# Attention in groups of four steps, with scores and maxima rotating over three places of PSUM

**Profiler page.** The page is one execution under the profiler, slowest core; times in us unless marked ns, Lnnn a source line. Parts: engine busy times, 40 slices in busy tenths (PEclk is TensorE's granted clock), DMA queues, the critical chain, the costliest instruction groups (busy, mean ns, idle before and its releaser), DMA issues.

```text
span 761.6 us, 9280 instructions; the slowest of 8 cores (756.6 to 761.6 us)
## 1 busy us (share of the span) xinstructions
PE 735.0 (97%) x3482; PEld 503.9 (66%) x3482; DVE 469.4 (62%) x526; ACT 327.6 (43%) x437; POOL 214.0 (28%) x145
## 2 busy tenths in 40 slices
PE   1899999999899999999999999999999999999998
PEld 0688888889555555555554688688888975555456
DVE  4865842026577887887877763874310566878682
ACT  0623533111455666556667520524321035655750
POOL 0122223000344444444444030150420023444500
PEclk9999999999999999999999999999999999999999
DMA  8288589756754666465625542177767389975622
GB/s 244 63 255 270 152 238 332 216 181 156 230 182 141 202 139 207 122 215 136 210 91 181 194 160 76 56 188 220 252 214 244 88 261 292 246 229 172 172 97 83
DMA packets 62237, 141.00 MB, mean 185 GB/s; under 512 B 10320, under 2 KB 28880, under 8 KB 60240
## 3 DMA queue, kind: packets, MB, share of 16 engines
q1 hardware_dynamic: 57584, 135.38, 58.8%
q0 software_dynamic: 2880, 4.87, 2.4%
q10 hardware_dynamic: 1728, 0.15, 0.2%
HBM read 105.47 MB, written 35.13 MB: 185 GB/s over the span
## 4 chain that ended last, share of the span: by engine, by line
PE 94%; DMA 3%; DVE 1%; issue 1%; SPq 0%; POOL 0%; ACT 0%; DVEq 0%; ACTq 0%; POOLq 0%
PE ps L724 17%; PE ps L652 15%; PE ps L654 15%; PE ps L653 15%; PE ps L692 10%; PE ps L711 9%; PE ps L714 9%; DMA R<-r_scratch 2%; PE ps L804 2%; DMA attn<-in_x 2%; PE ps L738 1%; PE ps L772 0%; PE ps L811 0%; DVE images L1285 0%; SPq L421 0%
## 5 line engine op out<-in xcount | busy, mean ns | idle before, releaser
L1136 DVE TENSOR_REDUCE nmax<-ps 128x1 f32<-128x1024 f32 x144 | 175.9, 1224 | 135.4 <-PE ps L692 135.2
L965 ACT ACTIVATE R_float<-ps 128x1024 f32<-128x1024 f32 x144 | 142.2, 1023 | 123.6 <-PE ps L714 123.5
L652 PE MATMUL ps<-R 128*128 128x512 f32 (+1 forms) x456 | 168.0, 368 | 2.3 <-DVE R L1292 2.3
L654 PE MATMUL ps<-R 128*128 128x512 f32 (+1 forms) x456 | 167.2, 367 | 0.0
L653 PE MATMUL ps<-R 128*128 128x512 f32 (+1 forms) x456 | 167.0, 366 | 0.0
L724 PE MATMUL ps<-R_float,images 128*64 128x512 f32 x576 | 139.0, 604 | 0.0
L652 PEld LDWEIGHTS ps<-R 128*128 128x128 f32 x456 | 85.7, 188 | 22.6 <-issue 7.8
L1425 POOL TENSOR_TENSOR accs<-accs,R_float 128x1024 f32<-128x1024 f32 x32 | 76.7, 2396 | 82.9 <-DVE accs L1155 82.9
L692 PE MATMUL ps<-Kmax,R 128*128 128x512 f32 x288 | 96.7, 418 | 0.0
L711 PE MATMUL ps<-R 128*128 128x512 f32 x288 | 92.7, 403 | 4.0 <-DMA R<-r_scratch 4.0
L653 PEld LDWEIGHTS ps<-R 128*128 128x128 f32 x456 | 85.7, 188 | 14.9
(11 more groups left out here) (74 smaller groups left out, 782.8 us busy)
## 6 DMA issues: line engine op xcount, KB each, us to landing
wraw<-in_wqkv SPq DMA_DIRECT2D x18, 768.0 KB, 7.7
R<-r_scratch SPq DMA_DIRECT2D x54, 256.0 KB, 4.6
k_scratch<-R SPq DMA_DIRECT2D x12, 1024.0 KB, 5.9
R<-k_scratch SPq DMA_DIRECT2D x24, 512.0 KB, 6.7
R<-q_scratch SPq DMA_DIRECT2D x18, 512.0 KB, 5.7
R<-q_scratch SPq DMA_DIRECT2D x32, 256.0 KB, 4.1
q_scratch<-R SPq DMA_DIRECT2D x12, 512.0 KB, 8.9
r_scratch<-R SPq DMA_DIRECT2D x24, 256.0 KB, 6.4
```

Source lines behind the costliest of these rows:

```text
L652: pe.matmul(out, a[0], b[0], start=first, stop=False)
L654: return pe.matmul(out, a[1], b[0], start=False, stop=last)
L965: act.activation(probs[u], D(u % 2), ACT.Exp, scale=SCALE).then_inc(probs_ready, 1)
L1136: dve.tensor_reduce(nmax[:, n % 2, j:j + 1], D(1) if spare and j % 2 else D(2), AX_X, ALU.max, negate=True).then_inc(max_taken, 1)
```

**Old kernel.**

- median of 3 runs: 765.8 us (765.69 to 787.59)
- the profiled execution's own time: 763.38 us
- its span, slowest core: 761.6 us (cores 756.6 to 761.6)
- granted TensorE clock: 0.998 to 1.0
- TensorE matmul busy: 735.0 us (97%), 3482 instructions
- VectorE busy: 469.4 us (62%)
- ScalarE busy: 327.6 us (43%)
- GpSimd busy: 214.0 us (28%)

**Reference program.**

```python
qkv = (x @ Wqkv).reshape(B, S, 3, 12, 64)          # layer 1 adds a bias; S = 32 * 32
rel_h = jnp.einsum('bhwc,hkc->bhwk', r_q, Rh)
rel_w = jnp.einsum('bhwc,wkc->bhwk', r_q, Rw)
bias = (rel_h[..., :, None] + rel_w[..., None, :]).reshape(B * 12, S, S)
scores = scale * jnp.einsum('bqc,bkc->bqk', q, k) + bias
attn = jax.nn.softmax(scores, axis=-1)
out = jnp.einsum('bqk,bkc->bqc', attn, v)
x = x + (out @ Wproj + bproj)                      # x entered attention through _gn
```

**Modification.** TensorE's work is issued in groups of four steps (the first pass of a layer begins with two groups of two). In a group the four scores and the four maxima go to three places of PSUM in a fixed order, and then the values of all four steps follow. The last two passes of a layer have no full maxima and use another order. The two accumulators of the exponentials' sums swap roles with each pass. In the ring, the tile that ScalarE copies from is the first instead of the last of a set, and the copies are chained. The orders on ScalarE, VectorE, GpSimd and of the DMA issues on SyncE are written out anew.

```diff
+GROUP = 4
+FULL_MAX, FULL_SCORE, BARE_SCORE = (2, 2, 1, 0), (0, 1, 0, 2), (0, 1, 2, 0)
+COPIES = ((0, 2), (0, 1), (2, 3))
+def groups_of(n):
+    return ((0, 2), (2, 2), (4, GROUP)) if n == 0 else ((0, GROUP), (4, GROUP))
+def acc_odd(l, n):
+    return accs[:, (PASSES[0] * l + n) % 2, :]
+def acc_even(l, n):
+    return accs[:, (PASSES[0] * l + n + 1) % 2, :]
 # TensorE
-            def two_steps(l, n, u):
-                max_ahead(l, n, u)
-                scores_ahead(l, n, u)
-                scores_ahead(l, n, u + 1)
-                max_ahead(l, n, u + 1)
+            def four_steps(l, n, u, taken_before, exps_before):
+                pe.wait_ge(probs_ready, exps_before)
+                if n == 0:
+                    pe.wait_ge(max_taken, taken_before)
+                max_ahead(l, n, u)
+                pe.wait_ge(max_taken, taken_before)
+                scores_ahead(l, n, u)
+                scores_ahead(l, n, u + 1)
+                pe.wait_ge(max_taken, taken_before + 1)
+                max_ahead(l, n, u + 1)
+                pe.wait_ge(probs_ready, exps_before + 1)
+                scores_ahead(l, n, u + 2)
+                pe.wait_ge(probs_ready, exps_before + 2)
+                max_ahead(l, n, u + 2)
+                pe.wait_ge(max_taken, taken_before + 2)
+                scores_ahead(l, n, u + 3)
+                pe.wait_ge(probs_ready, exps_before + 3)
+                max_ahead(l, n, u + 3)
+            def group(l, n, u, size):
 ...
                 if u == 0 and n > 0:
                     sums(l, n - 1)
-                values(l, n, u)
-                values(l, n, u + 1)
+                for v in range(u, u + size):
+                    values(l, n, v)
 # SyncE, the loads at the start of a layer's attention
+                sp.wait_ge(mt_done, 2 * CT * (l + 1))
+                load_q2(l, 1)
+                load_score_codes(1, range(1))
 ...
                 sp.wait_ge(v_dead, CT * l + 4)
+                load_channels(l, 1)
+                sp.wait_ge(max_done, steps_before(l, 1) + STEPS // 2)
+                load_km(3 if l == 0 else 5)
+                sp.wait_ge(bias_loaded[0][1], 16 * use_of(l, 0))
                 for i in range(2):
                     load_set_part(l, 1, i)
                 sp.wait_ge(v_dead, CT * (l + 1))
-                load_q2(l, 1)
-                load_score_codes(1)
+                load_score_codes(1, range(1, 2))
+                load_keys(1)
 # VectorE
+            def middle_pass(l, n):
+                max_ahead(l, n, 0)
+                max_ahead(l, n, 1)
+                turn_row(l, n + 1)
+                add(l, n, 3)
+                max_ahead(l, n, 2)
+                max_ahead(l, n, 3)
+                turn_sums(l, n - 1, QUARTER)
+                invert(l, n - 1, QUARTER)
+                add(l, n, 5)
+                max_ahead(l, n, 4)
+                dve.wait_ge(inverse_joined, joins_before(l, n))
+                spread_inverse(l, n - 1)
+                max_ahead(l, n, 5)
+                add(l, n, 7)
+                max_ahead(l, n, 6)
+                max_ahead(l, n, 7)
+                normalise(l, n - 1)
+                add_accumulators(l, n)
 # ScalarE
+            def middle_pass(l, n):
+                take_out(l, n - 1)
+                exps_ahead(l, n, 0)
+                exps_ahead(l, n, 1)
+                spread_max(l, n + 1)
+                exps_ahead(l, n, 2)
+                next_row(l, n + 1)
+                exps_ahead(l, n, 3)
+                join_inverse(l, n - 1)
+                for u in range(4, STEPS):
+                    exps_ahead(l, n, u)
+                copies_for(l, n + 2)
 # GpSimd, in each pass
+                        add_even(l, n, 2)
+                        add_even(l, n, 4)
+                        first_bias_rows(l, n + 1)
+                        add_even(l, n, 6)
```

More of the change, by code:

```diff
@@ L150, in w_slot, with score_pair, max_pair @@
     return {PAIR_CHUNKS[0]: "left", PAIR_CHUNKS[1]: "right", QKV_CHUNKS - 1: 0}.get(j, j % 2)
+def groups_of(n):
+    return ((0, 2), (2, 2), (4, GROUP)) if n == 0 else ((0, GROUP), (4, GROUP))
+def score_pair(l, n, u):
+    k = STEPS * n + u - AHEAD
+    if k < GROUP:
+        return u % 2
+    return (FULL_SCORE if k // STEPS + 2 < PASSES[l] else BARE_SCORE)[k % GROUP]
+def max_pair(l, n, j):
+    k = STEPS * (n - 2) + j + LATE
+    if k < 0:
+        return 1 if j % 2 else 2
+    if k < GROUP:
+        return 2
+    return FULL_MAX[k % GROUP]
 def after(engine, sem, value):
@@ L482, in load_max_codes, with load_score_codes @@
                 sp.dma_start(Km(c)[1:P:2, :].bitcast(F32), max_code_dram).then_inc(max_codes, 16)
-            def load_score_codes(i):
-                for e in range(2):
+            def load_score_codes(i, es=range(2)):
+                for e in es:
                     sp.dma_start(K1[i][e][1:P:2, :].bitcast(F32), score_code_dram).then_inc(score_codes[i], 16)
@@ L502, in load_channels, with during_pass @@
             def load_channels(l, n):
-                dst = ring.bitcast(F32)[CHANNELS, SET * (n % 2) + SET - 1, :]
+                dst = ring.bitcast(F32)[CHANNELS, SET * (n % 2), :]
                 sp.dma_start(dst, high_queries(l, n)).then_inc(channels_loaded, 16)
[L506 to L517, removed]
-                    load_km(2 * p + 1)
[L520 to L527, removed]
+            def during_pass(l, n):
+                p, g = place_of(l, n + 3)
+                if n + 3 < PASSES[l]:
+                    sp.wait_ge(max_done, steps_before(l, n + 2))
+                    load_qm(l, n + 3)
+                    if g == 0:
+                        load_km(2 * p)
+                if n + 2 < PASSES[l]:
+                    sp.wait_ge(sc_done, steps_before(l, n) + SET + 1)
+                    load_channels(l, n + 2)
+                if n + 3 < PASSES[l] and g == 0:
+                    sp.wait_ge(max_done, steps_before(l, n + 2) + STEPS // 2)
+                    load_km(2 * p + 1)
+                sp.wait_ge(sc_done, steps_before(l, n + 1))
+                if n + 2 < PASSES[l]:
+                    load_q2(l, n + 2)
+                p, g = place_of(l, n + 1)
                 keys = g == 0 and p + 1 < PAIRS
@@ L530, in during_pass @@
                     load_keys(p + 1)
-                if n > 0 and not last:
+                if n + 2 < PASSES[l]:
                     for i in range(2):
-                        load_set_part(l, n + 1, i)
+                        load_set_part(l, n + 2, i)
                 if keys and l == 0:
                     load_keys(p + 1)
-                next_max_ops(l, n + 3)
             def load_biases(l):
@@ L677, in token_group, with max_tile @@
                 return last
-            def max_tile(l, n, j, spare=False, start=False):
+            def max_tile(l, n, j):
                 p, e = place_of(l, n)[0], j // (STEPS // 2)
@@ L685, in max_tile @@
                     pe.wait_ge(km_loaded[c % 3], 16 * key_use(l, c))
-                if not (start and j < 2):
-                    after(pe, max_taken, steps_before(l, n) + j - (1 if spare else 0))
-                dst = D(1) if spare and j % 2 else D(2)
+                dst = D(max_pair(l, n, j))
                 for half in range(2):
@@ L708, in scores @@
                 ks = slice(u * P, (u + 1) * P)
+                dst = D(score_pair(l, n, u))
                 for e in range(2):
                     cols = slice(e * HALF, (e + 1) * HALF)
-                    pe.matmul(D(u % 2)[:, cols], K1[p % 2][e][:, ks], ring[:, SET * i + u % SET, cols], start=True, stop=False)
+                    pe.matmul(dst[:, cols], K1[p % 2][e][:, ks], ring[:, SET * i + u % SET, cols], start=True, stop=False)
                 for e in range(2):
                     cols = slice(e * HALF, (e + 1) * HALF)
-                    last = pe.matmul(D(u % 2)[:, cols], K2[p % 2][e][:, ks], Q2[i][:, cols], start=False, stop=True)
+                    last = pe.matmul(dst[:, cols], K2[p % 2][e][:, ks], Q2[i][:, cols], start=False, stop=True)
                 last.then_inc(sc_done, 1)
@@ L733, in sums @@
                     for e in range(2):
-                        done = pe.matmul(ps[own[e], 7, :], ones[:, :], acc[:, e * HALF:(e + 1) * HALF], start=True, stop=True,
+                        done = pe.matmul(ps[own[e], 7, :], ones[:, :], acc_odd(l, n)[:, e * HALF:(e + 1) * HALF], start=True, stop=True,
                                          tile_position=(0, HD * e))
@@ L746, in scores_ahead, with two_steps @@
                         pe.wait_ge(score_codes[1], 32 * (l + 1))
-                    scores(l, ahead, v)
+                    scores(l, ahead, v, guarded)
             def max_ahead(l, n, u):
-                of = n + (1 if u < LATE else 2)
-                if of < PASSES[l]:
-                    max_tile(l, of, (u - LATE) % STEPS)
-            def two_steps(l, n, u):
+                max_tile(l, n + (1 if u < LATE else 2), (u - LATE) % STEPS)
+            def two_steps(l, n, u, taken_before):
```

(162 more changed lines are left out.)

61 lines of the change are left out of this document (27 added, 34 removed).

**After the run.** The edit cost 2.5% of the run time.

The changed kernel takes 783.8 us, median of six runs (781.26 to 788.46), against 765.75 us before: a ratio of 1.025, 95% interval 1.021 to 1.029. It is slower. All ratios here leave out runs in which the cores of one die ran at a lower granted clock (787.59 and 810.25 us among the six of the kernel before), so they differ a little from the quotients of the medians.

The account below looks back on a forecast made before the run. The prediction took TensorE to bound attention, so only time between matmuls and stalls could be won. From 765.8 us it took 6.3 (turns) and 3.5 (bias-row waits), added 1.5 (key waiting): 757.5 us, 80% range 752 to 764.

Parts of the forecast that it names:

- I allow 1.5 us of new waiting: Layer 1's attention start: the second pass's keys now queue behind the ring loads, adding 1.5 us.
- the copies on ScalarE would stay hidden: Attention: ScalarE's copies, like the Pool additions, should stay hidden and add no time; no size given.
- The waits for bias rows at the two starts: Each layer's attention start: ring loads sent after bias rows win back 3.5 us of 4.0 waiting plus 1.6 at lower clock.
- The bound: Attention: TensorE sets the time, busy all 19.60 us of a pass-long stretch; VectorE, next busiest, works 16.09 us.
- The turns: Attention passes: groups of four halve TensorE's turns, saving about 0.19 us in each of 33 groups, 6.3 us.
- The three places: PSUM, each group: second maxima taken near 4.3 us, fourth scores want the place at 4.4; tight but fits.
- The way to slower: Fourth scores' place: VectorE late, TensorE waits 0.6 us in each of 33 groups, near 785 us; over 2% slower 0.06.

**Why the prediction was wrong.**

A pass is one pair of heads with 512 queries of each, in eight steps; a turn is TensorE's change from scores and maxima to value products and back; a place is two banks of PSUM; the ring's sets are the SBUF tiles with a pass's queries and bias rows.

- **The main cause, shown.** At the start of each layer's attention the loads for the second pass, and the ScalarE copies on which they wait, come too late. With these loads alone put back as they were, the second pass's ring set filled by DMA without copies, and the groups of four kept, the kernel took 769.3 us instead of 783.8 (ratio to before 1.007, interval 1.005 to 1.009, where the changed kernel has 1.025). With the changed kernel's own transfers and copies, only made sooner, it took 771.7 us (1.008, interval 1.005 to 1.011). So about three quarters of the loss by the ratios, and 14.5 of 18 us by the medians, is the moment at which those loads and copies run.
- **The step that failed** is "I allow 1.5 us of new waiting" for layer 1's second keys behind the ring loads, and with it that the copies on ScalarE would stay hidden. The waits for bias rows at the two starts did go, as forecast. But in their place came one wait of 8.95 us for those keys, and one of 4.46 us in layer 0, where ScalarE stood in order before copies whose data had not landed while TensorE needed its exponentials. After them TensorE ran at its lower clock level (granted 0.50 and 0.53), which cost 2.0 and 1.4 us more. That makes 16.8 of the 20.0 us by which the slowest core's span grew. At the keys three effects add up. On the slowest core TensorE asked for them 4.7 us after their first issue instead of 9.0. With the start loads put back and the groups of four kept this distance was 6.5 us, so some 2.5 us of it belong to the groups, which ask sooner, and 1.8 us to SyncE's order, in which the keys stand behind the second pass's ring set, and that behind ScalarE's copies. And the keys landed 11 us after issue instead of 8 to 9, as the ring set's loads were under way with them.
- **The bound.** The prediction said that TensorE sets the time of attention, being busy for all of a stretch of 19.60 us. Right, in undisturbed passes, before and after.
- **The turns.** It counted 0.19 us per turn, as excess of the maxima's matmuls next to the value products, saved in 33 groups, 6.3 us. The size was right in an undisturbed pass of two groups, which went from 20.0 to 19.6 us, but partly by luck. Of the saving, 0.32 us lie in the values themselves (3.58 us for four steps instead of twice 1.87), which the prediction did not count. The scores and maxima, where it had looked, gained almost nothing (5.93 us in a group of four, and 2.94 us in each of two groups of two), as the wait for a place, below, spent what the turn gave. The Trainium skill, page "TensorEngine Tiling (Array Packing)", section "Key Properties", says that changing the tiling mode drains TensorE; the traces agree in that each change between the 128-column matmuls and the 64-column value products costs time, by the numbers above.
- **The three places.** The prediction said that VectorE would free the place of the fourth scores at the last moment, but in time. Nearly right: its reduction ended at 317.33 us and the fourth scores began at 317.39 us, 0.54 us after the maxima ahead of them where a pair takes 0.46 us, and their first pair took 0.56 us, as pairs do after a wait. That is some 0.18 us per undisturbed group, about as much as the counted turn; all longer waits for maxima add to 0.7 us. The way to slower that the prediction named, 0.6 us of waiting at this place in each group, did not happen; that it ended near 785 us, close to the 783.8 us measured, is chance. A wait of VectorE's does come when the places are taken away: in groups of two with VectorE's new order and one place for all maxima, TensorE waited 32.4 us for maxima and the kernel took 813.8 us.
- **What was not seen.** A pass's gain of 0.4 us is spent again on short waits, because the groups ask sooner for what a pass reads. In a middle pass of the changed kernel the row of maxima is issued at 263.69 us and asked for at 274.51 - 2.79 = 271.72 us, 8.0 us later; before, in another middle pass, at 340.16 and 350.94 us, 10.8 us later. It was there then; now TensorE waits up to 2.8 us. With the start loads put back, layer 0's passes take 1.5 us less than before in the mean of the cores, where 0.4 us in each of some nine would be 3.6 us. When ScalarE's copies for the third pass were moved so that the 4.5 us wait in layer 0 went, the kernel still took 784.3 us: waits for rows and bias rows took up what was won.
- **What stays open.** The last 0.7% with the start loads put back goes in the traces with a wait of 2.0 to 3.5 us at layer 1's keys on seven of the eight cores and with waits for bias rows (11.2 us in eight waits on the slowest core), but no run isolated it. Groups of two in the last two passes of each layer did not win it back (771.6 us). Whether groups of four with every load issued earlier would be faster than the kernel before was not tried.

**What to carry to other kernels.**

When work on the busiest engine is regrouped, list for each transfer the time from its issue to its first use, before and after; here 9.0 us became 4.7 us for keys that took 8 to 11 us to land. Place a copy on an engine that works in order where its data has landed, if the busiest engine waits for what comes next on it; here ScalarE stood 6.0 us before such a copy, and TensorE 4.46 us behind it. A gain of 0.4 us per pass is worth only what the slack of the transfers lets through.

**What the runs showed of the hardware.**

- A 4 KB load issued by ScalarE landed after 2.5 us with no load of SyncE issued in the 5 us before it, and after 6.2 us among four loads of 128 and 256 KB.
- At the start of layer 1's attention, key loads of 512 KB landed after 8.2 us (median) in the kernel before, 8.7 us with the start loads put back, and 11.0 us in the changed kernel, where four loads of the ring set and one of the score codes were issued just ahead of them.
- After the 8.95 us wait, pairs of matmuls started every 0.85 us (granted clock 0.50, 1.2 GHz) instead of every 0.46 us (2.4 GHz) until about 4.4 us later. After a wait of 1.32 us in the kernel before (it ended at 627.31 us) the first pair took 0.57 us and the next ones 0.46 us.
- A turn between scores and maxima on 128 columns and value products on 64 costs about 0.35 us there and back, an estimate from rows of both kernels: 0.11 and 0.08 us in the maxima on either side, and 0.16 us in the values (1.87 us for eight matmuls, 3.58 us for sixteen).
- With all eight cores at dense matmuls the granted clock stayed at 0.998 to 1.0 in the profiled execution of the kernel before, and the lower averages of the changed kernel (0.988 to 0.996) come with its waits.
